# A routed expert layer: the table of expert blocks built from running counts, with unused places first

### What is the reference?

```python
x = conv_general_dilated(input, dw_kernel, ..., feature_group_count=C) + dw_bias     # 7 x 7, one filter a channel
x = layernorm over the channels                                                    # (N, H, W, C)
xf = x.reshape(T, C)                        # T = 32 * 56 * 56 = 100352 tokens, C = 128
logits = xf @ Wg + bg                       # E = 8 experts
topv, topi = top_k(logits, 2)
wts = softmax(topv)
priority = wts[:, 0]
order = argsort(-priority)                  # tokens with a clear first choice come first
cap = int(1.25 * T / E)                     # 15680 rows for each expert
...                                         # of each expert's rows the first cap in that order are kept
eb = buf[:-1].reshape(E, cap, C)
h = gelu(einsum('ecd,edf->ecf', eb, W1) + b1)          # 128 -> 512
y = einsum('ecf,efd->ecd', h, W2) + b2                 # 512 -> 128
contrib = yf[slot] * gate                   # added up over the two choices
return input + x_skip + layer_scale * moe
```

### What does the change do?

The table is built in another way. For each class the block number that its running row count has reached is taken at every fourth chunk (`marks`). For each expert these are put in order of time, their differences are the blocks that complete at each mark, and a scan gives how many of the expert's blocks are complete by then (`done_by`). The block at each place of the table is found by comparing its rank with `done_by`. Unused places come first and the used ones end at place 130 of 132. The count of chunks comes in steps of four. The comparisons of places on DVE (`spots`), the sign counts on ACT and the matmuls that summed the table (`tab`) go; one more PSUM bank serves the class ranks. In the expert phase one register load fetches a tile's four addresses, for loads and for stores, where before there was one for each address.

```diff
+POSITIONS_USED = 130
...
+    STEP = 4
+    MARKS = GR // STEP
+    EDGE = E * MARKS
...
@@ scalar, route phase
-            for e in range(E):
-                own = parts[:, :, class_of(e, e):class_of(e, e) + E - e]
-                last = act.activation(pay[:, e, e:E, 0:3], own.rearrange("p f o -> p o f"), ACT.Copy)
-                if e + 1 < E:
-                    last = act.activation(pay[:, e + 1:E, e, 0:3], own[:, :, 1:].rearrange("p f o -> p o f"), ACT.Copy)
-            last.then_inc(chunks_counted, 1)
             act.wait_ge(table_set, 1)
             act.dma_start(tables.where[0:1, 0:128, :, :], where_rows[:, 0, :, :]).then_inc(table_out, 16)
-            act.dma_start(chunks_row[0:1, 0:128, :], chunks_f[:, 0:E]).then_inc(table_out, 16)
             act.dma_start(tables.where[0:1, 128:POSITIONS, :, :], where_rows[0:REST, 1, :, :]).then_inc(table_out, 16)
-            act.dma_start(chunks_row[0:1, 128:POSITIONS, :], chunks_f[0:REST, E:2 * E]).then_inc(table_out, 16)
+            act.dma_start(chunks_row[0:1, 0:128, :], chunks_f[:, 0, :]).then_inc(table_out, 16)
+            act.dma_start(chunks_row[0:1, 128:POSITIONS, :], chunks_f[0:REST, 1, :]).then_inc(table_out, 16)
             act.wait_ge(table_out, 64)
 
         @block.tensor
@@ tensor, route phase
-            pe.wait_ge(chunks_counted, 2)
-            for e in range(E):
-                pe.wait_ge(spots_set, e + 1)
-                for o in range(E):
-                    pe.matmul(tab[:, e, :], spots[:, e * E + o, 0:128], pay[:, e, o, :], start=(o == 0), stop=(o == E - 1))
-                for o in range(E):
-                    last = pe.matmul(tab[0:REST, E + e, :], spots[:, e * E + o, 128:POSITIONS], pay[:, e, o, :],
-                                     start=(o == 0), stop=(o == E - 1))
-            last.then_inc(table_summed, 1)
             for i in range(len(low_bank), NRG):
                 class_ranks(i)
 
@@ vector, route phase
-            do(dve.tensor_scalar(limit_c[:], rows_c[:, 0:CLASSES], block_end[:, 0:1], -0.5, ALU.min, ALU.add))
-            do(dve.tensor_scalar(high[:], block_at, 1.0 / 16, -0.5 + 1.0 / 32, ALU.mult, ALU.add))
-            whole_part(high[:])
-            do(dve.tensor_scalar(parts[:, 0, :], high[:], 4096.0, None, ALU.mult))
-            do(dve.tensor_scalar(parts[:, 1, :], block_at, 256.0, block_half[:, 0:1], ALU.mult, ALU.add))
-            do(dve.tensor_tensor(parts[:, 1, :], parts[:, 1, :], parts[:, 0, :], ALU.subtract))
-            dve.tensor_tensor(limit_c[:], limit_c[:], starts[:, 0:CLASSES], ALU.add).then_inc(limit_set, 1)
+            dve.tensor_copy(marks[:, :, 0], block_at)
+            do(dve.tensor_scalar(marks[:, :, 1:MARKS], run[:, 0:CLASSES, STEP:GR:STEP], 1.0 / 128, -0.5 + 1.0 / 256, ALU.mult, ALU.add))
+            whole_part(marks[:, :, 1:MARKS])
+            do(dve.tensor_tensor(marks[:, :, MARKS], block_at, blocks_c[:], ALU.add))
             for e in range(E):
-                last = dve.tensor_copy(rows_e[:, e, e:E], rows_c[:, class_of(e, e):class_of(e, e) + E - e])
+                own_marks = marks[:, class_of(e, e):class_of(e, e) + E - e, :]
+                by_mark = seen[:, e, :].rearrange("p (r o) -> p o r", o=E)
+                last = dve.tensor_copy(by_mark[:, e:, :], own_marks)
                 if e + 1 < E:
-                    last = dve.tensor_copy(rows_e[:, e + 1:E, e], rows_c[:, class_of(e, e) + 1:class_of(e, e) + E - e])
+                    last = dve.tensor_scalar(seen[:, e + 1:, e:e + E * MARKS + 1:E], own_marks[:, 1:, :], 1.0 / 256, None, ALU.add)
             do(last)
-            do(dve.tensor_scalar(recip[:], rows_e[:], 1.0, None, ALU.max))
-            do(dve.tensor_scalar(neg_blocks[:], rows_e[:], 1.0 / 128, 127.0 / 128 - 0.5 + 1.0 / 256, ALU.mult, ALU.add))
-            do(dve.tensor_scalar(neg_blocks[:], neg_blocks[:], MAGIC, None, ALU.add))
-            do(dve.tensor_scalar(neg_blocks[:], neg_blocks[:], -1.0, MAGIC, ALU.mult, ALU.add))
-            others = lambda t: t.unsqueeze(2).to_broadcast([128, E, E, E])
-            mine = lambda t: t.unsqueeze(3).to_broadcast([128, E, E, E])
-            do(dve.tensor_scalar(rows_up[:], rows_e[:], block_up[:, 0:1], None, ALU.mult))
-            do(dve.tensor_tensor(ahead_n, others(rows_up[:]), not_first[:].unsqueeze(1).to_broadcast([128, E, E, E]), ALU.add))
-            do(dve.tensor_copy(pos[:], recip[:]))
-            do(dve.reciprocal(recip[:], recip[:]))
-            do(dve.tensor_tensor(ahead_q, ahead_n, mine(recip[:]), ALU.mult))
-            do(dve.tensor_scalar(ahead_q, ahead_q, MAGIC, None, ALU.add))
-            do(dve.tensor_scalar(ahead_q, ahead_q, MAGIC, None, ALU.subtract))
-            do(dve.tensor_tensor(ahead_r, ahead_q, mine(pos[:]), ALU.mult))
-            do(dve.tensor_tensor(ahead_r, ahead_n, ahead_r, ALU.subtract))
-            do(dve.scalar_tensor_tensor(ahead_q, ahead_r, 0.0, ahead_q, ALU.is_lt, ALU.subtract))
-            do(dve.tensor_scalar(ahead_q, ahead_q, 0.0, None, ALU.min))
-            do(dve.tensor_tensor(ahead_q, ahead_q, others(neg_blocks[:]), ALU.max))
-            do(dve.tensor_reduce(neg_pos[:], ahead_q, AX_X, ALU.add))
-            do(dve.tensor_scalar(missing[:], rows_e[:], block_row[:, 0:1], 1000.0, ALU.is_le, ALU.mult))
-            do(dve.scalar_tensor_tensor(pos[:], neg_pos[:], -1.0, missing[:], ALU.mult, ALU.add))
-            for e in range(E):
-                for o in range(E):
-                    last = dve.tensor_scalar(spots[:, e * E + o, :], ramp[:], pos[:, e, o:o + 1], None, ALU.is_equal)
-                last.then_inc(spots_set, 1)
-            dve.wait_ge(table_summed, 1)
-            do(dve.tensor_copy(address[:], tab[:, :, 0]))
-            do(dve.tensor_tensor(address[:], address[:], tab[:, :, 1], ALU.add))
-            do(dve.tensor_tensor(address[:], address[:], tab[:, :, 3], ALU.add))
-            place_two = lambda t: t.rearrange("p (h e) -> p h e", h=2)
-            dve.tensor_copy(where_rows[:, :, 0, :], place_two(address[:]))
-            do(dve.tensor_scalar(used[:], address[:], 0.0, None, ALU.is_gt))
-            do(dve.tensor_scalar(chunks_f[:], tab[:, :, 2], 0.5, 0.5 * (GR - 1), ALU.mult, ALU.add))
+            do(dve.tensor_tensor(fresh, seen[:, :, E:], seen[:, :, 0:EDGE], ALU.subtract))
+            do(dve.tensor_tensor_scan(flat(done_by), flat(edge_on[:]), flat(fresh), 0.0, ALU.mult, ALU.add))
+            do(dve.tensor_tensor(shift, seen[:, :, E:], done_by, ALU.subtract))
+            dve.tensor_copy(origin[:], shift[:, :, 0])
+            last_i = E * EDGE - 1
+            do(dve.tensor_tensor(flat(fresh)[:, 0:last_i], flat(shift)[:, 1:], flat(shift)[:, 0:last_i], ALU.subtract))
+            for h in range(2):
+                do(dve.tensor_scalar(rank[:, h, :], done_by[:, :, EDGE - 1], rank_base[:, h:h + 1], None, ALU.add))
+            for h in range(2):
+                for e in range(E):
+                    at = rank[:, h, e:e + 1]
+                    dve.scalar_tensor_tensor((shift, sieve)[h][:, e, :], done_by[:, e, :], at, fresh[:, e, :], ALU.is_le, ALU.mult,
+                                             accum_out=moved[:, h, e:e + 1])
+                    last = dve.tensor_scalar(sieve_n[:, h * E + e, :], done_by[:, e, E - 1::E], at, 0.0, ALU.is_le, ALU.add,
+                                             accum_out=passed[:, h, e:e + 1])
+            do(last)
+            do(dve.tensor_tensor(address[:], moved[:], rank[:], ALU.add))
+            do(dve.tensor_tensor(address[:], address[:], origin[:].unsqueeze(1).to_broadcast([128, 2, E]), ALU.add))
+            do(dve.tensor_scalar(used[:], rank[:], 0.0, None, ALU.is_ge))
+            do(dve.scalar_tensor_tensor(address[:], address[:], 256.0, used[:], ALU.mult, ALU.mult))
+            dve.tensor_copy(where_rows[:, :, 0, :], address[:])
+            do(dve.tensor_scalar(chunks_f[:], passed[:], float(STEP), float(STEP - 1), ALU.mult, ALU.add))
             do(dve.tensor_tensor(chunks_f[:], chunks_f[:], used[:], ALU.mult))
-            do(dve.tensor_scalar(chunks_f[:], chunks_f[:], 1.0, None, ALU.add))
+            do(dve.tensor_scalar(chunks_f[:], chunks_f[:], 1.0, float(GR), ALU.add, ALU.min))
             do(dve.tensor_scalar(used[:], used[:], -1.0, 1.0, ALU.mult, ALU.add))
-            do(dve.tensor_tensor(place_two(used[:]), place_two(used[:]), dump[:].unsqueeze(1).to_broadcast([128, 2, E]), ALU.mult))
-            dve.tensor_tensor(where_rows[:, :, 1, :], place_two(address[:]), place_two(used[:]), ALU.add).then_inc(table_set, 1)
+            do(dve.tensor_tensor(used[:], used[:], dump[:].unsqueeze(1).to_broadcast([128, 2, E]), ALU.mult))
+            dve.tensor_tensor(where_rows[:, :, 1, :], address[:], used[:], ALU.add).then_inc(table_set, 1)
 
             for i, (c0, c1) in enumerate(RANK_GROUPS):
                 dve.wait_ge(class_lower, 2 + i)
@@ sync, expert phase
+            numbers = count()
+
+            def addresses(q, e, way, blocks):
+
```

(74 more changed lines are left out.)

### What did one profiled run look like?

How to read it: one execution, slowest core, us unless ns; L and a number is a source line. 1 busy time by engine, 2 the same in 40 slices (tenths; PEclk the granted TensorE clock), 3 DMA queues, 4 the chain that set the end, 5 groups by cost and what they waited for, 6 DMA issues and landing times. The chain is left out here.

```text
span 7257.9 us, 77541 instructions
## 1 busy us (share of the span) xinstructions
PE 5066.4 (70%) x20517; PEld 2657.6 (37%) x20517; DVE 2421.7 (33%) x4879; ACT 1540.1 (21%) x3769; POOL 1893.5 (26%) x1983
## 2 busy tenths in 40 slices
PE   9999991200100008888888777777776999999999
PEld 3655591100000004333333333333343555454454
DVE  0022269910000002111221112111127667777664
ACT  2233364200000002222222222222220111111111
POOL 0000002277777770000000000000005444444441
PEclk9999995555555559898999999999997999999999
DMA  8877792143333331111111111111115444444441
GB/s 172 183 191 193 178 262 88 59 139 116 122 119 116 118 111 52 50 50 50 50 50 50 50 50 50 50 50 50 50 53 190 144 147 154 148 145 151 151 140 55
DMA packets 1026572, 788.13 MB, mean 109 GB/s; under 512 B 592849, under 2 KB 934786, under 8 KB 1022082
## 3 DMA queue, kind: packets, MB, share of 16 engines
q1 hardware_dynamic: 874546, 421.96, 21.8%
q0 software_dynamic: 84224, 257.01, 10.9%
q10 hardware_dynamic: 67408, 105.16, 4.2%
HBM read 444.05 MB, written 339.75 MB: 108 GB/s over the span
## 5 line engine op out<-in xcount | busy, mean ns | idle before, releaser
L1413 PE MATMUL cp<-padded,taps_o 128*128 128x448 f32 x4032 | 1578.3, 547 | 62.5 <-DVE padded L1601 62.5
L1109 PE MATMUL xt_ps<-ident_e,rows_in 128*128 128x128 f32 x1040 | 182.4, 300 | 1676.3 <-DMA rows_in<-xy 1675.8
L1167 ACT ACTIVATE hid<-hid_ps,b_cols 128x512 f32<-128x512 f32 (+1 forms) x1056 | 717.2, 681 | 2748.5 <-PE hid_ps L1117 2747.0
L1125 PE MATMUL y_ps<-hid,w_sb 128*128 128x512 f32 (+1 forms) x2112 | 1078.6, 660 | 0.4 <-DVE yt L1192 0.4
L1413 PEld LDWEIGHTS cp<-padded,taps_o 128*128 128x128 f32 x4032 | 758.0, 191 | 783.6 <-issue 749.5
L1186 DVE COPY xt<-xt_ps 128x512 f32<-128x512 f32 (+1 forms) x264 | 180.4, 684 | 2516.9 <-PE xt_ps L1109 2516.9
L1117 PE MATMUL hid_ps<-xt,w_sb 128*128 128x512 f32 (+1 forms) x2112 | 939.2, 587 | 3.0 <-DVE xt L1186 3.0
L1380 POOL DMA_INDIRECT y_ring<-xy,index_o x784 | 799.2, 1019 | 244.2 <-issue 241.1
L448 POOL DMA_INDIRECT xy<-twice,slots x784 | 770.0, 982 | 255.9 <-issue 255.1
L1109 PEld LDWEIGHTS xt_ps<-ident_e,rows_in 128*128 128x128 f32 x1040 | 117.0, 148 | 1887.2 <-DMA rows_in<-xy 1453.9
L80 POOL MEMSET ident_o<- 128x128 f32 x1 | 0.2, 207 | 2731.9 <-POOLq L992 2731.9
(11 more groups left out here) (311 smaller groups left out, 3598.5 us busy)
## 6 DMA issues: line engine op xcount, KB each, us to landing
rows_in<-xy SPq DMA_DIRECT2D x1040, 64.0 KB, 1.8
xy<-rows_out SPq DMA_DIRECT2D x1040, 64.0 KB, 1.6
xin<-in_x_dram SPq DMA_DIRECT2D x256, 196.0 KB
conv<-rows ACTq DMA_DIRECT2D x256, 196.0 KB
pix<-conv SPq DMA_DIRECT2D x224, 224.0 KB, 5.1
xn<-hat SPq DMA_DIRECT2D x112, 448.0 KB, 4.5
chunk<-xn POOLq DMA_DIRECT2D x112, 448.0 KB, 3.7
logits<-xn SPq DMA_DIRECT2D x112, 448.0 KB, 4.2
```

What stands on the lines that cost most here:

```text
L1109: last = pe.transpose(xt_ps[e % 2][:, k * 128:(k + 1) * 128], rows_in[e][:, k, :], ident[:])
L1125: last = pe.matmul(y_ps[:, 0:cols], w2_sb[e][:, f, :], hid[e % 2][:, f, 0:cols], start=(f == 0), stop=(f == NH - 1))
L1167: act.activation(hid[e % 2][:, f, 0:cols], hid_ps[f][:, 0:cols], ACT.Gelu, bias=b1_cols[:, e * NH + f:e * NH + f + 1]).then_inc(hid_ready, 1)
L1413: last = pe.matmul(cp[i % 2][:, 0:HB * W], taps[:, t, :], padded[b][:, img, hb * HB + kh:hb * HB + kh + HB, kw:kw + W], start=(t == 0), st ...
```

### How fast was the old version?

| | |
|---|---|
| median time | 7258.95 us |
| the profiled execution's own time | 7259.78 us |
| its span | 7257.9 us |
| PE busy | 5066.4 us (70%) |
| DVE busy | 2421.7 us (33%) |
| ACT busy | 1540.1 us (21%) |
| POOL busy (scatter x784 and gather x784 in it) | 1893.5 us (26%) |
| DMA, mean over the span | 109 GB/s |

### What happened to the run time?

New time over old: 0.7415, so faster.

The kernel after takes 5382.01 us, the median of four runs (5377.23 to 5387.92), against 7258.15 us before (now the median of four runs): the ratio is 0.7415 with a 95% interval of 0.7402 to 0.7428.

A forecast was written before the change was run, and what follows sets the result against it. The prediction took the kernel to wait at the join of scatter and experts, with PE setting the pace afterwards. 7259 - 1157 (waits removed) + 30 (overlap and clock) = 6132 us, range 6080 to 6240 us.

The forecast's parts named there:

- Four addresses per load save SyncE work that nothing waited for: Expert phase, SyncE's address reads: reading four addresses at once was credited with no gain in time.
- after the start PE sets the pace at 10.4 us a tile: Expert phase after its start: PE, not the scatter, sets the pace; eight tiles take 83 us against 40 us of scatter.
- two long waits: PE idle 429.3 us before its first tile and 727.8 us after four tiles; 1157 us to be removed.
- The granted clock: TensorE's clock in the expert phase: tiles stay at 10.4 us; only a low clock at the start was counted as added.
- The wait for the scatter: Join of scatter and experts: PE's 429.3 and 727.8 us of waiting go, 1157 us removed.
- experts with few rows: Claimed cause of the first-round waits: such experts' first four blocks fill late, and SyncE's fixed order holds all tiles behind.
- The start: PE's first tile: biases ready at 1537.5 us, twelve chunks scattered at about 1543 us, so experts start there.
- The table's arithmetic: Table building on VectorE: wide subtractions, scan and 32 sums even against 12.8 us of comparisons and small operations removed.
- The price of the overlap: Scatter beside experts: loads lengthen from shared DMA and TensorE starts at low clock; 30 us added in all.

### Why was the prediction wrong?

**The main cause of the outcome.** Two things, which hardly depend on each other, made the kernel 1876 us faster. The new table let the experts run beside the scatter: with the four-address read in both kernels, the old table takes 6532 us and the new one 5382 us, so 1150 us. And the four-address read took the pace of the expert phase away from SyncE: with the new table in both kernels, one read for each address takes 6130 us and one read for four takes 5382 us, so 748 us; with the old table it is 728 us. The prediction had the first and put the second at nothing.

**The step that failed** is its sentence "Four addresses per load save SyncE work that nothing waited for", and with it the step before, that after the start PE sets the pace at 10.4 us a tile. PE did not set the pace. It was busy for 84% of the stretch behind the scatter at a granted clock of 0.91, and waited about 2.2 us for its rows at nearly every tile. SyncE issued four loads and four stores for each tile and read nine values from SBUF into registers, one after the other: its queue's timeline repeats every 10.0 to 10.6 us, with 13.0 us once in eight tiles, and SyncE waited for results only 5 times in 264 tiles. With nine reads turned into three, SyncE needs 7.0 us a tile, measured behind the scatter with half of the second layer's matmuls left out so that PE was no limit, and PE needs 7.7 us. Single reads given back to the loads alone cost 350 us, to the stores alone 373 us, both together 748 us: the reads cost time on the queue that was the bottleneck, those issued ahead too. Not all of it is the reads themselves. Wherever single reads stand, SyncE also pauses once in each turn of its loop, about 2.7 us, some 81 of the 748 us by estimate, and the instruction queue carries 268 to 300 packets in place of 120; that this is the fetching of a longer loop is not shown. The page before listed PE's wait for rows, and the prediction read it as two long waits only. PE waited 1675.8 us for tiles of rows in 240 waits; the two long ones are 1157 us, and the 519 us left over are 238 waits of 2.2 us, nearly one for every tile. On the page, SyncE has no row of busy time, since register and DMA-issuing instructions aren't counted as busy, so a saturated SyncE looks like an idle one.

**The granted clock.** The prediction kept the clock of the kernel before in its 10.4 us. It went with the waits: with four-address reads and the old table, with nothing overlapped, the clock from 3000 to 3500 us is 1.00; with the new table and single reads it is 0.90. In the kernel after it is 1.00, the 2.4 GHz level, from 1600 to 2700 and from 2800 to 3500 us.

**The wait for the scatter** was sized rightly: 1157 us forecast, 1150 us measured; with single reads kept, the new table takes 6130 us, where 6132 us were forecast for the whole change. Its cause was only half right, and the right size is in part luck: the change also put the blocks in a new order, for which the prediction gave no credit. The prediction put both waits on experts with few rows. With unused places first and the old order kept, the kernel takes 5781 us and the first tile starts at 1940 us, so the wait of tile 0 came from the order in which the old table laid the blocks, which takes the rows of every class as spread evenly over the chunks. With the new order and the unused places last, tiles 0 to 3 start at once and the fifth then waits 1144 us, to 2726 us, and the kernel takes 6535 us. That is no faster than the old table in both respects (6532 us): the cure of the shorter wait is worth nothing until the longer one is gone. The unused places first are worth 751 us alone (6532 to 5781 us). With the unused places first, the right order is worth 399 us; with the right order, the unused places are worth 1153 us. That the expert of the fifth tile has few rows fits this, but no run counts them, and which classes fill late, and why, no run here shows.

**The start** was right: forecast 1537.5 to 1543 us, measured 1543.9 us. Weights and bias matmuls set it, and the chunk counts in steps of four do not: with the weights of the first layer loaded first it came at 1532 us and the kernel took 11.6 us less. With counts in steps of 16 it came at 1600 us. The table's arithmetic, which the prediction took as even, costs about 6 us: PE's first instruction of the expert phase comes at 1508.6 us in place of 1502.4 us.

**The price of the overlap** was forecast at 30 us and does not show in the kernel after: PE did 3.10 matmuls per us both beside the scatter and after it, and the scatter's last store starts at 2719.6 us in place of 2716.2 us. It is there on SyncE and hidden behind PE. With single reads, where SyncE sets the pace, the rate is 2.19 matmuls per us beside the scatter and 2.25 behind it, by estimate 30 us in all. With four-address reads and half of the second layer's matmuls left out, it is 2.67 and 2.82.

**Four DMAs as issue work.** The Trainium skill, in "DMA: Bandwidth & Descriptors", section "Issuing engines are not separate DMA queues", says that the sequencer's time to start a DMA is usually small beside the DMA itself. It was not small here: in the kernel before, a load's four DMAs take 1.93 us on SyncE's queue, 0.48 us each, where one of them lands after 1.8 us at the median, and with the reads SyncE spent 10.0 us or more on eight of them.

### What carries over to other kernels?

If no engine is busy throughout in the stretch that matters, and PE waits a little for a DMA at nearly every tile, look at the timeline of the queue that issues these DMAs, and at whether that queue ever waits for anything; an issuing queue that never waits is the first suspect, however idle the page makes it look. Here making its instructions fewer, and then giving them back one part at a time, proved it. Split an engine's total waiting by count before crediting it to the long waits: 1676 us in 240 waits were two waits and a tax on every tile. Where a queue served in a fixed order has several waits that overlap in time, cure the longest first: the right order of blocks was worth nothing while the unused places stood last, and 399 us once they stood first. When reads or other instructions leave a loop, compare the instruction queue's packets too: the loop may also have lost a pause at its turn.

### What did the runs show of the hardware?

One read of an SBUF word into a SyncE register took 0.65 us between the DMAs of a store: a store's four DMAs took 3.87 us with a read between them and 1.93 us without. One read of four words cost little more: from the end of a load's DMAs to the first DMA of the next store SyncE took 1.25 us where it reads four words first (single reads for the loads only), and 0.92 us where it reads one (single reads for the stores only), so about 0.3 us for three more words. The cost is of the instruction far more than of the word. The Trainium skill, in "Runtime: NRT & Kernel Launch", section "Instruction fetch mechanics", gives about 200 ns per register for reads from HBM even in bulk. No run here reads registers from HBM; from SBUF the three further words came at 0.1 us each, half of that.

The scatter's indirect stores took 0.97 us each at the median beside the experts' loads and stores, and 0.98 us without them. The other way round there is a small effect: where SyncE's queue sets the pace, the tiles came 3 to 5% slower beside the scatter (2.19 against 2.25 and 2.67 against 2.82 matmuls per us).
